# Hidden layer and gate row in PSUM, a gate row loaded once, eight probability buffers, fewer warm-up matmuls and a new order of work in a cross-attention and expert kernel

### Which function is being tuned?

```python
# x, ctx: (32, 64, 256) f32; two experts with 512 hidden units each
x = x + softmax(layernorm(x) @ ctx.T / 16, masked) @ ctx     # per batch; 0 where all is masked
n = layernorm(x)
h0 = gelu(n @ W0a.T + b0a);  out0 = h0 @ W0b.T + b0b
h1 = relu(n @ W1a.T + b1a);  out1 = h1 @ W1b.T + b1b
e = argmax(softmax(n @ Wg.T))                               # one expert for each token
return x + where(e == 0, out0, out1)
```

### What was edited?

The hidden layer is no longer written to a buffer `hid` in SBUF: `bend` (for the last block) and `merge` write it back into its PSUM bank, `keep_hi` and `hidden_low` read it there, and the next first product into that bank waits for `hidden_low`. The gate row is loaded into one partition, and a matmul spreads it into the PSUM bank `ps_y[1]`; warm-up matmuls write to `ps_y[0]`. There are eight buffers of probabilities instead of four, and the turned ones have a place for each tile. The second tile of the last unit goes to another bank, and the last second product is done tile by tile. Bias loads move to SyncE's queue; output buffers lie in the raw output weights. The order of the work changes on all engines, and the number of warm-up matmuls goes from 329 to 191. Seven weight choices stay on ScalarE.

```diff
...
-        gate_rows = sb("gate_rows", [P, E, D])
-        gate_diff = sb("gate_diff", [P, D])
+        gate_rows = sb("gate_rows", [1, E, D])
+        gate_row = sb("gate_row", [1, D])
+        ones_f = sb("ones_f", [1, P])
...
-        probs = sb("probs", [P, 4, S])
-        probs_t = sb("probs_t", [P, 2, P])
+        probs = sb("probs", [P, 8, S])
+        probs_t = sb("probs_t", [P, NT // 2, P])
...
-        hid = sb("hid", [P, 2, 2, GROUP])
...
-        part = sb("part", [P, TILES, D])
-        out_sb = sb("out_sb", [P, 2, TILES, D])
...
+        out_sb = wo[:, 0:2 * TILES].rearrange("p (s t) d -> p s t d", s=2)
+        part = wo[:, 2 * TILES:3 * TILES]
...
+        gate_diff = ps_y[1][:, 0:D]
...
+        def y_of(u, t):
+            return ps_read[1][:, 0:D] if (u, t) == (UNITS - 1, 1) else ps_y[u % 2][:, half(t)]
...
+            def load_biases():
+                sp.dma_start(b_in_sb[:, :], b_in).then_inc(b_in_loaded, 16)
+                sp.wait_ge(raw_zero, 1)
+                for i in (0, 32):
+                    sp.dma_start(b_out_raw[i:i + 1], b_out).then_inc(b_out_loaded, 16)
...
             load_ctx(1)
+            load_biases()
             load_ctx_t(2)
...
-                if t >= 4:
-                    act.wait_ge(probs_turned, att_of_tile(t - 4).a + 1)
-                act.activation(probs[:, t % 4], score_ps(t), ACT.Exp, bias=shift[:, t:t + 1], scale=rstd[:, t:t + 1],
+                if t >= 8:
+                    act.wait_ge(probs_turned, att_of_tile(t - 8).a + 1)
+                act.activation(probs[:, t % 8], score_ps(t), ACT.Exp, bias=shift[:, t:t + 1], scale=rstd[:, t:t + 1],
...
-                if A.a:
-                    act.wait_ge(read_done, A.t0)
-                act.copy(probs_t[:, 0:A.n // 2], ps_score[:, 256:256 + A.n * S]).then_inc(probs_t_done, 1)
+                act.copy(probs_t[:, A.t0 // 2:A.end // 2], ps_score[:, 256:256 + A.n * S]).then_inc(probs_t_done, 1)
...
-                    act.wait_ge(hid_hi_done, n - 1)
-                    act.wait_ge(hid_lo_done, n - 1)
                     for c in range(2):
                         k = e * EC + 2 * q + c
-                        last = act.activation(hid[:, q, c], ps_hid[q][:, c * GROUP:(c + 1) * GROUP],
+                        last = act.activation(ps_hid[q][:, c * GROUP:(c + 1) * GROUP], ps_hid[q][:, c * GROUP:(c + 1) * GROUP],
                                               ACT.Relu if e else ACT.Gelu, bias=b_in_sb[:, k:k + 1])
                 last.then_inc(curve_done, 1)
...
-                act.copy(hid_hi[:, q], hid[:, q]).then_inc(hid_hi_done, 1)
+                act.copy(hid_hi[:, q].rearrange("p c n -> p (c n)"), ps_hid[q][:, :]).then_inc(hid_hi_done, 1)
...
             act.dma_start(mask_u8[:, :], mask.rearrange("h b s -> (h b) s")).then_inc(mask_loaded, 16)
-            act.wait_ge(raw_zero, 1)
-            for i in (0, 32):
-                act.dma_start(b_out_raw[i:i + 1], b_out).then_inc(b_out_loaded, 16)
-            act.dma_start(gate_rows[:, :, :], gate_w.to_broadcast([P, E, D])).then_inc(gate_loaded, 16)
-            act.dma_start(b_in_sb[:, :], b_in).then_inc(b_in_loaded, 16)
+            act.dma_start(gate_rows[:, :, :], gate_w).then_inc(gate_loaded, 16)
             centre(0)
             centre(1)
+            centre(2)
             keep_xc_t(0)
-            centre(2)
             centre(3)
+            keep_xc_t(1)
+            centre(4)
+            centre(5)
             exps(0)
             exps(1)
-            centre(4)
-            centre(5)
+            centre(6)
+            centre(7)
             keep_probs_t(ATT[0])
-            keep_xc_t(1)
-            centre(6)
+            keep_xc_t(2)
             biases()
-            centre(7)
-            keep_xc_t(2)
+            keep_xc_t(3)
             exps(2)
             exps(3)
-            keep_xc_t(3)
+            wi_hi(0)
             keep_probs_t(ATT[1])
+            wi_hi(1)
+            add_square(0)
+            add_square(1)
             centre(8)
-            add_square(0)
             centre(9)
-            add_square(1)
+            centre(10)
+            centre(11)
+            keep_xc_t(4)
             exps(4)
-            add_up(ATT[0])
-            centre(10)
             exps(5)
             exps(6)
+            keep_xc_t(5)
             exps(7)
-            keep_xc_t(4)
-            centre(11)
+            wo_hi(0)
             keep_probs_t(ATT[2])
+            add_up(ATT[0])
             add_square(2)
             add_square(3)
             centre(12)
-            keep_xc_t(5)
-            wi_hi(0)
-            wi_hi(1)
+            centre(13)
             add_up(ATT[1])
             exps(8)
             exps(9)
...
-                if u:
-                    dve.wait_ge(hid_hi_done, n - 1)
-                    dve.wait_ge(hid_lo_done, n - 1)
                 for c in range(2):
                     k = EC + 2 * q + c
-                    last = dve.scalar_tensor_tensor(out=hid[:, q, c], in0=ps_hid[q][:, c * GROUP:(c + 1) * GROUP],
+                    last = dve.scalar_tensor_tensor(out=ps_hid[q][:, c * GROUP:(c + 1) * GROUP], in0=ps_hid[q][:, c * GROUP:(c + 1) * GROUP],
                                                     scalar=bias_sel[:, u % 2, k:k + 1], in1=curve[:, q, c],
                                                     op0=ALU.add, op1=ALU.max)
...
-                dve.tensor_tensor(hid_lo[:, q], hid[:, q], hid_hi[:, q].bitcast(F32), ALU.subtract
+                dve.tensor_tensor(hid_lo[:, q].rearrange("p c n -> p (c n)"), ps_hid[q][:, :],
+                                  hid_hi[:, q].rearrange("p c n -> p (c n)").bitcast(F32), ALU.subtract
...
-                dve.wait_ge(second_done, 2 * s + 4)
                 dve.wait_ge(part_done, 1)
                 dve.wait_ge(stored[s % 2], 32 * (s // 2))
                 for t in range(TILES):
-                    dve.scalar_tensor_tensor(out=out_sb[:, s % 2, t], in0=ps_y[(s + 1) % 2][:, half(t)],
+                    dve.wait_ge(second_done, 2 * s + 4 + t)
+                    dve.scalar_tensor_tensor(out=out_sb[:, s % 2, t], in0=y_of(UNITS - 1, t),
                                              scalar=chosen[:, 1, t:t + 1], in1=part[:, t],
                                              op0=ALU.mult, op1=ALU.add).then_inc(out_done, 1)
...
-                dve.tensor_tensor(gate_diff[:, :], gate_rows[:, 0], gate_rows[:, 1], ALU.subtract
-                                  ).then_inc(gate_diff_ready, 1)
+                dve.tensor_tensor(gate_row[:, :], gate_rows[:, 0], gate_rows[:, 1], ALU.subtract
+                                  ).then_inc(gate_row_done, 1)
...
-                    pe.matmul(ps_y[1][:, 0:P], zeros[:, :], zeros[:, :], start=True, stop=True)
+                    pe.matmul(ps_y[0][:, 0:P], zeros[:, :], zeros[:, :], start=True, stop=True)
...
+            def spread_gate():
+                pe.wait_ge(ones_f_ready, 1)
+                pe.wait_ge(gate_row_done, 1)
+                pe.matmul(gate_diff, ones_f[:, :], gate_row[:, :], start=True, stop=True).then_inc(gate_spread, 1)
...
-                    pe.wait_ge(curve_done, n - 1)
-                    pe.wait_ge(hid_done, min(n - 1, 2 * (SLOTS - 1)))
+                    pe.wait_ge(hid_lo_done, n - 1)
                 pe.wait_ge(x2t_hi_done, s + 1)
...
+                    if u == 1:
+                        pe.wait_ge(gate_done, NT)
                     if u >= 2:
                         pe.wait_ge(out_done, u - 1)
+                    if u == UNITS - 1:
+                        pe.wait_ge(x2_done, NT)
                     for t in range(TILES):
-                        pe.matmul(y[:, half(t)], ones_r[:, :], bias(), start=(t == 0), stop=False,
+                        pe.matmul(y_of(u, t), ones_r[:, :], bias(), start=(t == 0 or u == UNITS - 1), stop=False,
...
+            def last_product():
+                u = UNITS - 1
+                pe.wait_ge(hid_hi_done, 2 * u + 2)
+                pe.wait_ge(hid_lo_done, 2 * u + 2)
+                for t in range(TILES):
+                    toks = slice(t * P, (t + 1) * P)
+                    for c in range(2):
+                        w_hi, w_lo = (wo_all[:, E - 1, part, 2 + c, :] for part in range(2))
+                        pe.matmul(y_of(u, t), hid_hi[:, 1, c, toks], w_hi, start=False, stop=False,
+                                  skip_group_check=True)
+                        pe.matmul(y_of(u, t), hid_hi[:, 1, c, toks], w_lo, start=False, stop=False,
+                                  skip_group_check=True)
+                        last = pe.matmul(y_of(u, t), hid_lo[:, 1, c, toks], w_hi, start=False, stop=(c == 1),
+                                         skip_group_check=True)
+                    last.then_inc(second_done, 1)
...
             keep_warm(40)
             turn_xc(0)
-            keep_warm(6)
-            scores(ATT[0])
+            keep_warm(12)
...
             rank(ATT[1])
-            scores(ATT[3])
-            keep_warm(32)
```

(169 more changed lines are left out.)

94 lines of the change are left out of this document (46 added, 48 removed).

### What does the profiler show before the change?

One profiled execution on the slowest core, in us unless ns is written; L12 is line 12 of the kernel. 1 busy time (PEld: TensorE's weight loads), 2 busy tenths in 40 slices (PEclk: granted clock), 3 DMA queues, 4 the chain that ended last, 5 costly groups with the idle time before them and its releaser, 6 DMA issues.

```text
span 110.9 us, 3110 instructions
## 1 busy us (share of the span) xinstructions
PE 97.0 (87%) x1080; PEld 90.3 (81%) x1080; DVE 72.6 (65%) x219; ACT 77.9 (70%) x189; POOL 58.1 (52%) x79
## 2 busy tenths in 40 slices
PE   3947998988989999978989999989999999999800
PEld 4936787857977986957989999979999999999700
DVE  6414878968896797959699476748196674252710
ACT  0724995998998999796998799779397724565000
POOL 2923030586836775787067774498357117444060
PEclk9996799999999999999999999999999999999995
DMA  1899999997222131532240233512511102202011
GB/s 50 249 264 390 422 378 404 387 368 288 90 54 91 34 116 48 157 136 101 81 114 3 72 125 110 157 45 80 127 64 47 53 0 95 95 6 95 0 47 47
DMA packets 8835, 15.22 MB, mean 137 GB/s; under 512 B 1266, under 2 KB 5362, under 8 KB 8564
## 3 DMA queue, kind: packets, MB, share of 16 engines
q1 hardware_dynamic: 6944, 10.52, 27.7%
q0 software_dynamic: 1536, 4.23, 10.8%
q10 hardware_dynamic: 340, 0.27, 1.7%
HBM read 10.79 MB, written 4.23 MB: 135 GB/s over the span
## 4 chain that ended last, share of the span: by engine, by line
PE 44%; ACT 16%; SPq 11%; DMA 10%; issue 7%; DVE 6%; ACTq 1%; POOLq 1%; POOL 1%; DVEq 0%
DMA x_sb<-x 10%; PE ps_y L1143 7%; PE ps_y L1135 7%; PE ps_y L1137 7%; PE ps_hid L1096 6%; PE ps_hid L1098 6%; PE ps_hid L1102 6%; ACT wi_sel L462 3%; SPq L273 3%; ACT square L499 3%; SPq L270 3%; ACT probs L484 2%; SPq L267 2%; SPq L279 2%; PE ps_turn L1071 2%
## 5 line engine op out<-in xcount | busy, mean ns | idle before, releaser
L1004 PE MATMUL ps_y<-zeros 128*128 128x128 bf16 x329 | 24.2, 234 | 1.7 <-POOL ident L387 1.7
L381 POOL DMA_INDIRECT out<-out_sb,slot_rows x16 | 16.7, 1046 | 15.6 <-DVE out_sb L816 7.9
L1004 PEld LDWEIGHTS ps_y<-zeros 128*128 128x128 bf16 x329 | 22.1, 106 | 2.5 <-DVE zeros L854 1.6
L809 DVE TENSOR_TENSOR hid_lo<-hid,hid_hi 128x512 fp32r<-128x512 f32 x18 | 12.7, 708 | 10.7 <-ACT hid_hi L547 10.2
L367 POOL DMA_INDIRECT routed<-rows,place x16 | 16.4, 1023 | 5.4 <-issue 4.5
L1135 PE MATMUL ps_y<-wo_all,hid_hi 128*128 (+1 forms) x72 | 17.9, 282 | 0.0
L1137 PE MATMUL ps_y<-wo_all,hid_hi 128*128 (+1 forms) x72 | 17.9, 282 | 0.0
L375 POOL TENSOR_SCALAR x2n<-slot_rows 128x256 f32<-128x256 f32 x16 | 10.6, 667 | 9.5 <-DMA slot_rows<-routed 9.4
L547 ACT CAST hid_hi<-hid 128x512 fp32r<-128x512 f32 x18 | 11.2, 623 | 6.1 <-DVE hid L799 3.6
L1096 PE MATMUL ps_hid<-x2t_hi,wi_sel 128*128 128x256 f32 x56 | 14.2, 290 | 0.3 <-DVE hid L799 0.3
L799 DVE SCALAR_TENSOR_TENSOR hid<-ps_hid,bias_sel,curve 128x256 f32<-128x256 f32 x28 | 12.0, 475 | 3.8 <-ACT curve L527 3.6
(11 more groups left out here) (95 smaller groups left out, 194.3 us busy)
## 6 DMA issues: line engine op xcount, KB each, us to landing
slot_rows<-routed SPq DMA_DIRECT2D x8, 260.0 KB, 2.9
x_sb<-x SPq DMA_DIRECT2D x8, 256.0 KB, 8.5
ctx_t_sb<-ctx_t SPq DMA_DIRECT2D x8, 256.0 KB, 7.0
ctx_sb<-ctx SPq DMA_DIRECT2D x8, 256.0 KB, 9.2
wi<-w_in SPq DMA_DIRECT2D x1, 1024.0 KB, 8.8
wo<-w_out SPq DMA_DIRECT2D x1, 1024.0 KB, 12.2
gate_rows<-gate_w ACTq DMA_DIRECT2D x1, 256.0 KB, 6.6
routed<-rows,place POOLq DMA_INDIRECT x16, 2.7
```

The lines of the kernel that those rows point to most:

```text
L381: pool.indirect_dma_start(out, bass.IndirectOffsetOnAxis(ap=ids, axis=0), out_sb[:, s % 2, t], None).then_inc(stored[s % 2], 16)
L809: dve.tensor_tensor(hid_lo[:, q], hid[:, q], hid_hi[:, q].bitcast(F32), ALU.subtract).then_inc(hid_lo_done, 1)
L1004: pe.matmul(ps_y[1][:, 0:P], zeros[:, :], zeros[:, :], start=True, stop=True)
```

### How fast was the old version?

| what | before |
|---|---|
| time, median of 3 (lowest to highest) | 113.7 us (113.15 to 114.16) |
| profiled execution: its own time, its span | 112.75 us, 110.9 us |
| busy share of the span: TensorE, VectorE, ScalarE, GpSimd | 87%, 65%, 70%, 52% |
| granted TensorE clock, mean | 0.973 |
| warm-up matmuls (line 1004) | 329, 24.2 us busy |
| weight choices (line 462) | 7, 13.4 us busy |
| end of the last input load in the chain of waits | 24.55 us |

### What was predicted before the run?

Bounds: TensorE's dense feed-forward stretch, about 57 to 105 us, and crowded ScalarE and VectorE ahead of it. 113.7 - 1.5 - 1.0 + 0.4 gave about 111.6; with relief on ScalarE, 111.2 us, 8 in 10 between 108.0 and 114.2.

### Did it help?

The edit saved 4.0% of the run time.

The changed kernel took 110.26 us (median of four runs, 109.14 to 111.35), the kernel before 113.93 us beside it; the ratio is 0.960, with an interval of 0.948 to 0.973. Measured a second time, it was 109.79 against 113.97 us, ratio 0.964 (0.959 to 0.970). Ratios leave disturbed executions, and the profiled one, out and medians do not, so the two can differ by a per cent. The profiled execution took 109.64 us; its span is 107.8 us where it was 110.9.

What follows compares the result with a forecast made beforehand.

Steps and rivals of the forecast that it cites:

- Casts moved into ScalarE's idle time: ScalarE's output-weight and input-weight casts go earlier, into slack of 2 us; the dense feed-forward stretch starts 1.5 us earlier.
- The last product by tiles: At the kernel's end, finishing the last product tile by tile sends one scatter out earlier, saving about 1.0 us.
- The small gate load: The smaller gate load was said to lie beside the path to the dense stretch and was given nothing.
- Fewer warm-ups: 191 instead of 329 warm-up matmuls were said to lie beside the path and were given nothing.
- Holding the bank until the low part is made: Hidden bank held some 3.2 us plus hand-overs; TensorE mostly has other products first, so 0.4 us of stalls in all.
- The other side: A 1.9 us weight choice lengthens the hold to over 4 us; five stalls of 1 us or more, ending at 116 us.

### Why was the prediction right, and where its steps were not?

Forecast were 111.2 us and a faster kernel; measured were 110.26 and, a second time, 109.79 us. **The main cause: TensorE begins its feed-forward work earlier, because the first tokens land sooner and ScalarE, busy for 10.00 of 10 us between 10 and 20 us instead of 7.94, rounds the weights in what was idle time; and in the new order it loses less time to gaps and warm-ups after that, 5.56 us instead of 7.21. The first feed-forward product starts 1.24 us earlier, the last matmul ends 2.50 us earlier, and 0.6 us more come from the end.** With the roundings put back late the kernel took 111.84 us, a ratio to the kernel before of 0.979 where the changed one has 0.964 on another chip. With the large gate load put back it took 112.05 us, ratio 0.971, with an interval that overlaps that of the changed kernel.

No single part was seen to do it. The new order of the queues alone took 112.2 to 115.6 us, median 113.98 (the kernel before beside it: 114.19); with the small gate load added, 111.76 (113.5); with all of the change but the hidden layer in PSUM, 111.36 (113.97); with that too, 109.79 (113.97). These steps come from different sets of runs, so their sizes are rough. But the order is needed for the rest: all the new buffers in the old order took 127.44 us, although the first feed-forward product began at 38.01 us there. An early start is of use only if the queues then keep up.

That the sum came out within 1 us is in part luck: it had the start too small by 1.0 us and the end too large by 0.4, and gave nothing to a load that moved the start.

- *Casts moved into ScalarE's idle time start the dense stretch 1.5 us earlier.* The mechanism is right. With the four casts put back late the kernel took 111.84 us, 1.7 us more by the ratios, and ScalarE had 1.74 us idle between 10 and 20 us. Together with the other parts the dense stretch ended 2.5 us earlier, so as the whole of what lies ahead of the end the term was too small.
- *The last product by tiles saves 1.0 us.* The mechanism is right, the size was not: 0.6 us (from the last matmul's end to the end of the span 5.44 us instead of 6.04). The first scatter starts 0.19 us after the last matmul instead of 0.80; the second still follows 1.27 us behind it on GpSimd, so only the head start of the first tile counts.
- *The small gate load lies beside the path and is worth nothing.* The traces show this step wrong: in the new order with early casts the first feed-forward product starts at 36.80 to 38.41 us with the small load and at 39.02 to 40.45 us with the large one. What that is worth in time is not clear of noise: with the large load put back alone the kernel took 112.05 us against 109.79 on the same chip (2.3 us by the medians, 0.7 by the ratios). I had looked at the end of the loads, 24 us; what mattered was their beginning. The median token load takes 7.9 to 9.2 us to land beside the 256 KB and 6.6 to 7.3 us without them, and the third pair comes 0.4 to 2.8 us later. The Trainium skill, "DMA: Bandwidth & Descriptors", section "Queues, rings and completion order", says that each DMA engine alternates packet by packet between the queues that have work for it. The later third pair, 9.51 to 10.84 us instead of 8.03 to 9.12 us, is in keeping with that; the turns of the packets themselves no run here shows.
- *Fewer warm-ups are worth nothing.* Right: with 191 of them and nothing else changed, the kernel took 114.16 us against 114.19, ratio 0.995. They fill waits, so time is saved only where the waits go.
- *Holding the bank until the low part is made costs 0.4 us of stalls.* Mis-sized. In the new order there is one such wait, 1.3 us at 64 us, in both profiled executions; in the old order the hold costs 11 to 12 us of waits. Whether the hidden layer in PSUM costs or saves time in the new order is not settled: the kernel took 109.79 us with it and 111.36 us with the hidden layer in SBUF, but between the first feed-forward product and the last matmul the traces differ by only 0.3 us. I had reckoned the hold, 3.2 us, against the products in between, which gave no size for either order: queues of three engines decide how long the hold lasts.
- *The other side: a weight choice between activation and rounding lengthens the hold.* It happened, once instead of five times: a weight choice of 1.91 us ahead of a rounding at 62 us is the 1.3 us wait.

Open remains whether the hidden layer in PSUM brings time at all in the new order, and how the gain divides among the order, the small load and the early casts beyond these rough sizes; the deep probability buffers and the moved bias loads were not tried alone.

### What carries over to other kernels?

Before giving a load no price because the loads end late, look at who waits at the beginning: a transfer that is wanted only later can push back the first tiles, and with them the first product that depends on them. A longer hold on a buffer cannot be priced without the order of the queues: here the same buffers took 127.4 us in one order and 109.8 in the other. A busy share is not useful work either: gaps and warm-up matmuls have to be counted together. Take such changes apart in both directions, since the sum of the parts was not the whole.

### What did the runs show of the hardware?

GpSimd and VectorE slowed each other. GpSimd's normalisation of 128x256 f32 mostly takes some 550 ns. With the hidden layer in SBUF, where VectorE's low part reads two SBUF operands, the longest of sixteen took 883 to 1,115 ns in five kernels, and the low part itself, mostly 693 ns, took up to 1,131 ns with the new order and the hidden layer in SBUF. The kernel before, with a mean of 667 ns:

```profile
L375 POOL TENSOR_SCALAR x2n<-slot_rows x16: 543/553/1095, 35.4 to 82.4; 128x256 f32<-128x256 f32 x16
```

That is the view by tile of the kernel before (min, median and max ns). At 70.94 us there a pair of them took 2.07 us while two low parts ran on VectorE from 70.93 to 72.58 us. With the hidden layer in PSUM none of the sixteen took more than 556 ns in the kernel after, and no low part more than 693 ns:

```profile
L390 POOL TENSOR_SCALAR x2n<-slot_rows x16: 545/553/556, 35.3 to 74.7; 128x256 f32<-128x256 f32 x16
```

The Trainium skill, "SBUF — State Buffer", section "SBUF: two separate sides", says that a VectorE instruction with two SBUF inputs and a GpSimd instruction that reads SBUF exclude each other for the whole of whichever began first. The traces agree: the longest, 1,095 ns, is about twice the usual time, and with one operand in PSUM the long ones are gone in all five traces that have this in the new order (565 ns at most). With it in the old order one still took 847 ns, beside another VectorE subtraction of two SBUF operands, the low part of the output weights.

The granted clock fell early in the attention where the tokens came late. Between 10 and 20 us it was 0.70, 0.83, 0.87 and 0.87 in four of the five traces with the large gate load, and 1.00 in all six with the small one. TensorE had stood still before it fell, but that alone does not tell when it falls: after 2.42 us without a matmul, ending at 9.54 us, it was 0.50 from 10 to 16 us (new order, old buffers), and after 2.54 us, ending at 9.44 us, it stayed at 1.00 (the changed kernel with the large load). Of its two levels, 0.50 is 1.2 GHz and 1.00 is 2.4 GHz.
